# Two weights on ScalarE's DMA queue, and two more products in float32r

### What is the reference?

```python
x = x + zX * lap_feature(x) + zY * lap_sequence(x) + zR * x * (1 - x)   # reflected second differences
x = x + einsum(x, W_subject[id]) + bias[id]                               # one 128x128 matrix per batch row
h = relu(x @ wi.T + 2 * (x @ cia.T) @ cib.T + 2 * (x @ eia[id].T) @ eib[id])
x = x + h @ wo.T + 2 * (h @ coa.T) @ cob.T + 2 * (h @ eoa[id].T) @ eob[id]  # 512 hidden, rank 16 parts
p = softmax(mask(v . tanh(x @ W1 + b1)))
x = x + (p @ x) / count(mask)
```

### Which lines change?

`second` and `w_subject` are issued by ScalarE behind `first`. ScalarE gathers the first eight matrices before it makes `twice` and `bias`; `a1h`/`a1l` are made early. VectorE takes `x1b` of the first quarter behind the second quarter's `x1`. TensorE does all `common_out` first, the wi sum behind `subject_rows(0)`, and `high_products(0)` behind `subject_rows(1)`. `down(1)` becomes `high_down(1)` and `low_down(1)`, between the halves of `high_products(1)`. Step 1's `up` becomes `split_up(1)` with `midh` and `midl`, behind all of step 2's mid products. The core of the diff:

```diff
@@ SyncE
             sp.dma_start(x[0], by_batch(x_t)).then_inc(s["d_x0"], 16)
-            sp.dma_start(second_sb[:], second).then_inc(s["d_second"], 16)
             sp.wait_ge(s["com_zeroed"], 5)
             sp.dma_start(com[0:P:P // COMMON_ROWS], common).then_inc(s["d_common"], 16)
-            sp.dma_start(wsub[:], w_subject).then_inc(s["d_wsub"], 16)
@@ GpSimd
             gather(*helped[3:])
+            pool.wait_ge(s["a1h_ready"], 1)
+            pool.tensor_tensor(a1l[:], win[:, W_IN["a"]], f32(a1h[:]), ALU.subtract).then_inc(s["a1l_ready"], 1)
             add_bias(1)
-            pool.wait_ge(s["d_late"], 16)
-            pool.wait_ge(s["x2l_ready"], 1)
-            grow_by_rate(2)
...
             pool.tensor_tensor(b1l[:], bin_[:], f32(b1h[:]), ALU.subtract).then_inc(s["b1l_ready"], 1)
+            pool.wait_ge(s["d_late"], 16)
+            pool.wait_ge(s["x2l_ready"], 2)
+            grow_by_rate(2)
@@ ScalarE
+            def split_mid(n):
+                act.wait_ge(s["mid_ready"], n + 1)
+                act.copy(midh[:, 0:P * STEPS[n]["n"]], mid[:, step_tokens(STEPS[n])]).then_inc(s["midh_ready"], 1)
...
             act.dma_start(first_sb[:], first).then_inc(s["d_first"], 16)
+            act.dma_start(second_sb[:], second).then_inc(s["d_second"], 16)
+            act.dma_start(wsub[:], w_subject).then_inc(s["d_wsub"], 16)
             act.wait_ge(s["warm_ready"], 1)
             act.activation(warmed[:], warm[:], ACT.Tanh)
-            word = dict(enumerate(load_words(act, 0, 1)))
+            word = dict(enumerate(load_words(act, 0, 2)))
+            act.wait_ge(s["d_wsub"], 16)
+            gather(0, 8)
             act.wait_ge(s["d_common"], 16)
             act.activation(twice[:], com[:, COMMON["wi_a"]], ACT.Copy, scale=ALPHA).then_inc(s["twice_ready"], 1)
             act.wait_ge(s["bias_done"], 1)
             act.copy(bias[:], PS_BIAS[:, 0:B]).then_inc(s["bias_ready"], 1)
-            act.wait_ge(s["d_wsub"], 16)
-            gather(0, 8)
-            word |= dict(enumerate(load_words(act, 1, 2), 1))
             copy_rows(0)
-            gather(8, 11)
+            gather(8, 16)
+            act.wait_ge(s["d_win"], 16)
+            act.copy(a1h[:], win[:, W_IN["a"]]).then_inc(s["a1h_ready"], 1)
             split_wi(0)
             split_wi(1)
-            gather(11, 16)
-            copy_rows(1)
             act.wait_ge(s["d_bin"], 16)
             act.copy(b1h[:], bin_[:]).then_inc(s["b1h_ready"], 1)
+            copy_rows(1)
...
             exp(0)
+            split_mid(1)
             tanh(1)
@@ VectorE
             add_x1(0)
...
-            add_bias(0)
             dve.wait_ge(s["d_x1"], 16)
             inner_neighbours(1)
...
             add_up(1)
+            react_to(1)
+            dve.wait_ge(s["bias_ready"], 1)
+            add_x1(1)
+            add_bias(0)
             high_x2(0)
-            react_to(1)
-            add_x1(1)
             add_x2(0)
...
             add_x2(1)
+            split_x2(1)
             pick_low(0)
             pick_low(1)
-            split_x2(1)
...
             turn(0)
+            split_mid(1)
+            pick_mid(2)
             add_x3(1)
-            pick_mid(2)
@@ TensorE
-            pe.wait_ge(s["twice_ready"], 1)
-            for cols in by_group(K):
-                pe.matmul(PS_WI[:, cols], twice[:], com[:, COMMON["wi_b"]][:, cols], start=not cols.start, stop=False)
             pe.wait_ge(s["across_ready"], 1)
             common_out(0)
+            common_out(1)
+            common_out(2)
+            common_out(3).then_inc(s["wo_done"], 1)
             pe.wait_ge(s["d_x1"], 16)
             second_difference(1)
             pe.wait_ge(s["x1_ready"], 1)
             subject_rows(0, 0, 1)
+            pe.wait_ge(s["twice_ready"], 1)
+            for cols in by_group(K):
+                pe.matmul(PS_WI[:, cols], twice[:], com[:, COMMON["wi_b"]][:, cols], start=not cols.start, stop=False)
             pe.wait_ge(s["d_win"], 16)
-            add_base(0, 1, 2)
+            add_base(0, 1)
             turn_rows(0)
-            add_base(3).then_inc(s["wi_done"], 1)
-            common_out(1)
-            common_out(2)
-            common_out(3).then_inc(s["wo_done"], 1)
-            high_products(0)
+            add_base(2, 3).then_inc(s["wi_done"], 1)
             pe.wait_ge(s["across_ready"], 2)
             pe.wait_ge(s["x1_ready"], 2)
             subject_rows(1, 0, 1)
+            high_products(0, *range(K))
             down(0)
             turn_rows(1)
             rest_products(0)
             low_products(0)
-            down(1)
-            high_products(1)
+            high_down(1)
+            high_products(1, 0, 1)
+            low_down(1)
+            high_products(1, 2, 3)
...
-            to_mid(2, 0)
-            to_mid(2, 1)
-            up(1)
-            to_mid(2, 2)
-            to_mid(2, 3)
+            for k in range(K):
+                to_mid(2, k)
+            split_up(1)
+            to_out(2, 0)
+            to_out(2, 1)
             attend(1)
-            for k in range(K - 1):
-                to_out(2, k)
+            to_out(2, 2)
+            to_out(2, 3)
             score(1)
-            to_out(2, K - 1)
             up(2)
```

More of the change, by code:

```diff
@@ L55 @@
     "near_ready", "along_ready", "second_done", "across_ready", "grow_ready", "rest_ready", "react_ready", "sums_ready",
-    "x1_ready", "x1b_ready",
+    "x1_ready", "x1b_first", "x1b_ready",
     "twice_ready", "bias_done", "bias_ready", "wb_ready", "wb_helped", "y_done", "rows_done", "rows_ready", "expert_ready",
@@ L290, in _ @@
             gather(*helped[3:])
+            pool.wait_ge(s["a1h_ready"], 1)
+            pool.tensor_tensor(a1l[:], win[:, W_IN["a"]], f32(a1h[:]), ALU.subtract).then_inc(s["a1l_ready"], 1)
             add_bias(1)
-            pool.wait_ge(s["d_late"], 16)
-            pool.wait_ge(s["x2l_ready"], 1)
-            grow_by_rate(2)
             pool.wait_ge(s["d_bin"], 16)
             pool.wait_ge(s["b1h_ready"], 1)
+            pool.wait_ge(s["x2l_ready"], 1)
             pool.tensor_tensor(b1l[:], bin_[:], f32(b1h[:]), ALU.subtract).then_inc(s["b1l_ready"], 1)
+            pool.wait_ge(s["d_late"], 16)
+            pool.wait_ge(s["x2l_ready"], 2)
+            grow_by_rate(2)
             pool.wait_ge(s["d_wout"], 16)
@@ L304, in _ @@
             add_bias(2)
-            pool.wait_ge(s["a1h_ready"], 1)
-            pool.tensor_tensor(a1l[:], win[:, W_IN["a"]], f32(a1h[:]), ALU.subtract).then_inc(s["a1l_ready"], 1)
             pool.wait_ge(s["b2h_ready"], 1)
@@ L427, in _ @@
             gather(28, 32)
-            act.copy(a1h[:], win[:, W_IN["a"]]).then_inc(s["a1h_ready"], 1)
             act.copy(b2h[:], wout[:, W_OUT["b"]]).then_inc(s["b2h_ready"], 1)
@@ L432, in _ @@
             split_x2(1)
-            act.wait_ge(s["mid_ready"], 1)
-            act.copy(midh[:], mid[:, 0:T]).then_inc(s["midh_ready"], 1)
+            split_mid(0)
             split_low(2)
@@ L509, in add_bias @@
                 bs = batches(i)
-                dve.wait_ge(s["bias_ready"], 1)
                 dve.wait_ge(s["x1_ready"], i + 1)
-                dve.tensor_tensor(x1b[:, bs], x1[:, bs], over_batch(bias[:, bs]), ALU.add).then_inc(s["x1b_ready"], 1)
+                dve.tensor_tensor(x1b[:, bs], x1[:, bs], over_batch(bias[:, bs]), ALU.add).then_inc(s["x1b_first"], 1)
             def high_x2(i):
                 dve.wait_ge(s["y_done"], i + 1)
-                dve.wait_ge(s["x1b_ready"], i + 1)
+                dve.wait_ge(s["x1b_ready" if i else "x1b_first"], 1)
                 dve.tensor_tensor(by_batch(x2h[:, tokens(i)]), by_batch(PS_Y[i][:, 0:P * PARTS[i][1]]),
@@ L531, in add_last_x2 @@
                     dve.wait_ge(s["y_done"], 3)
-                    dve.wait_ge(s["x1b_ready"], 3)
+                    dve.wait_ge(s["x1b_ready"], 2)
                 dve.tensor_tensor(by_batch(x2[:, ts]), by_batch(PS_Y[2][:, w * h:w * (h + 1)]), x1b[:, bs], ALU.add)\
@@ L574, in pick_mid, with split_mid @@
                                   over_batch(expert[:, bs]), ALU.mult).then_inc(s["mid_ready"], 1)
+            def split_mid(n):
+                w = P * STEPS[n]["n"]
+                dve.wait_ge(s["midh_ready"], n + 1)
+                dve.tensor_tensor(midl[:, 0:w], mid[:, step_tokens(STEPS[n])], f32(midh[:, 0:w]), ALU.subtract)\
+                    .then_inc(s["midl_ready"], 1)
             def add_x3(n):
@@ L703, in _ @@
             split_x2(2)
-            dve.wait_ge(s["midh_ready"], 1)
-            dve.tensor_tensor(midl[:], mid[:, 0:T], f32(midh[:]), ALU.subtract).then_inc(s["midl_ready"], 1)
+            split_mid(0)
             pick_low(2)
@@ L822, in base, with high_down, low_down @@
                 return PS_HID[K * c + k][:, cols], wih[:, ks], wil[:, ks], x2h[:, ts], x2l[:, ts], cols.start == 0, False
-            def high_down():
+            def high_down(i):
                 pe.wait_ge(s["a1h_ready"], 1)
```

(25 more changed lines are left out.)

### What does the profiler show before the change?

The page is one execution under the profiler, slowest core; times in us unless marked ns, Lnnn a source line. Parts: engine busy times, 40 slices in busy tenths (PEclk is TensorE's granted clock), DMA queues, the critical chain, the costliest instruction groups (busy, mean ns, idle before and its releaser), DMA issues.

```text
span 48.5 us, 1195 instructions
## 1 busy us (share of the span) xinstructions
PE 44.4 (92%) x388; PEld 38.0 (78%) x388; DVE 33.4 (69%) x89; ACT 23.6 (49%) x76; POOL 18.9 (39%) x37
## 2 busy tenths in 40 slices
PE   3999999999999999999999999999999999899400
PEld 3999897968999888887686788588999989769200
DVE  2339899998869599999649999392756351656600
ACT  0910475755199989950408240657590020547400
POOL 5219369966952802504999920000004200050000
PEclk9999999999999999999999999999999999999999
DMA  0598999920000000000000000000000000000191
GB/s 0 88 230 257 380 357 380 407 109 21 0 7 0 0 0 0 0 0 0 7 7 0 0 0 0 0 0 14 0 0 0 0 0 0 0 0 14 51 337 45
DMA packets 1910, 3.28 MB, mean 68 GB/s; under 512 B 224, under 2 KB 1120, under 8 KB 1904
## 3 DMA queue, kind: packets, MB, share of 16 engines
q1 hardware_dynamic: 1616, 2.99, 18.4%
q10 hardware_dynamic: 288, 0.22, 1.4%
HBM read 2.69 MB, written 0.52 MB: 66 GB/s over the span
## 4 chain that ended last, share of the span: by engine, by line
PE 90%; DVE 2%; issue 1%; ACT 1%; DVEq 1%
PE bank L747 15%; PE bank L748 14%; PE bank L755 12%; PE bank L760 8%; PE bank L793 5%; PE bank L768 5%; PE bank L997 4%; PE bank L813 3%; PE bank L1012 2%; PE bank L855 2%; PE bank L868 2%; PE bank L780 2%; PE bank L965 2%; PE bank L862 2%; PE bank L802 2%; PE bank L950 2%
## 5 line engine op out<-in xcount | busy, mean ns | idle before, releaser
L566 DVE SCALAR_TENSOR_TENSOR hl<-bank,hh 128x512 fp32r<-128x512 f32 x8 | 5.3, 687 | 2.2 <-ACT hh L361 2.2
L361 ACT ACTIVATE hh<-bank 128x512 fp32r<-128x512 f32 x8 | 4.8, 600 | 3.2 <-PE bank L755 3.0
L336 ACT COPY wb<-wsub 128x128 f32 x26 | 6.0, 300 | 0.6 <-DMA wsub<-w_subject 0.6
L269 POOL TENSOR_TENSOR part<-e,rden 128x128 f32<-128x128 f32 (+1 forms) x2 | 0.7, 348 | 13.6 <-DVE rden L626 13.6
L760 PE MATMUL bank<-const-float32-0.0 128*128 128x128 f32 x16 | 3.9, 423 | 0.8 <-PEq L1173 0.8
L760 PEld LDWEIGHTS bank<-const-float32-0.0 128*128 128x128 f32 x16 | 3.6, 330 | 0.7 <-issue 0.7
L747 PE MATMUL bank<-hh,woh 128*128 128x256 f32 (+1 forms) x12 | 4.0, 336 | 0.0
L747 PE MATMUL bank<-hh,a2h 128*128 128x256 f32 (+1 forms) x12 | 4.0, 333 | 0.0
L755 PE MATMUL bank<-hl,woh 128*128 128x256 f32 (+1 forms) x12 | 3.8, 320 | 0.0
L748 PE MATMUL bank<-hh,wol 128*128 128x256 f32 (+1 forms) x12 | 3.8, 319 | 0.0
L748 PE MATMUL bank<-hh,a2l 128*128 128x256 f32 (+1 forms) x12 | 3.8, 318 | 0.0
(11 more groups left out here) (144 smaller groups left out, 125.4 us busy)
## 6 DMA issues: line engine op xcount, KB each, us to landing
wout<-w_out SPq DMA_DIRECT2D x1, 576.0 KB, 6.6
wsub<-w_subject SPq DMA_DIRECT2D x1, 512.0 KB, 3.9
win<-w_in SPq DMA_DIRECT2D x1, 320.0 KB, 4.2
bin_<-b_in SPq DMA_DIRECT2D x1, 256.0 KB, 5.5
late_sb<-late SPq DMA_DIRECT2D x1, 256.0 KB, 5.6
out<-res SPq DMA_DIRECT2D x1, 256.0 KB, 2.2
x_sb<-x_next SPq DMA_DIRECT2D x1, 192.0 KB, 3.8
pin<-pool_in SPq DMA_DIRECT2D x1, 146.0 KB, 6.5
```

The costliest lines, as they stand in the source:

```text
L336: act.copy(wb[:, b], wsub[:, bass.ds(at, D)]).then_inc(s["wb_ready"], 1)
L361: act.activation(hh[:, c, k], PS_HID[K * c + k][:], ACT.Relu).then_inc(s["hh_ready"], 1)
L566: dve.scalar_tensor_tensor(out=hl[:, c, k], in0=PS_HID[K * c + k][:], scalar=0.0, in1=f32(hh[:, c, k]), op0=ALU.max, op1=ALU.subtract).the ...
```

### What were the times without the change?

| | before |
|---|---|
| median of 3 runs | 50.16 us (49.92 to 50.51) |
| profiled execution, its own time | 50.4 us |
| its span in the profile | 48.5 us |
| granted TensorE clock | 1.0 throughout |
| TensorE busy / weight loads | 44.4 us (92%) / 38.0 us (78%) |
| VectorE / ScalarE / GpSimd busy | 33.4 (69%) / 23.6 (49%) / 18.9 us (39%) |
| chain that ended last | TensorE 90%, VectorE 2%, ScalarE 1% |
| w_subject, 512 KB | 3.9 us from issue to landing |
| x_next, 192 KB | 3.8 us |
| w_in, 320 KB | 4.2 us |
| common, 88 KB | 3.4 us |

### What was predicted before the run?

TensorE was taken to bound the kernel almost throughout, VectorE to set the pace from 6.8 to 13 us. 50.16 - 0.25 (front) - 0.12 (rank product) - 0.08 (up product) - 0.1 (attend's gap) = 49.6, set to 49.7 us, range 49.1 to 50.4.

### What happened to the run time?

Change in run time: +1.7%.

| | before | changed |
|---|---|---|
| median, 6 runs each | 50.25 us (49.92 to 50.62) | 51.64 us (51.05 to 52.32) |
| ratio, 95% interval | | 1.017 (1.011 to 1.023) |
| profiled execution / its span | 50.4 / 48.5 us | 51.21 / 49.4 us |
| `common` landed (issue + time) | 1.63 + 3.4 = 5.0 us | 1.61 + 4.7 = 6.3 us |
| `w_subject` landed | 2.23 + 3.9 = 6.1 | 1.66 + 5.3 = 7.0 |

The account below looks back on a forecast made before the run.

Parts of the forecast that it names:

- The step that failed: Front: w_subject off SyncE's queue lets x_next and w_in issue some 0.57 us earlier, gathers begin up to 0.6 us sooner.
- the rest of the front: From 6.8 to 13 us: second quarter's `x1` 0.6 to 1.0 us sooner, most given back; 0.25 us counted for the front.
- `x1b` leaves the chain: Front, VectorE: `x1b` of 0.55 us no longer precedes the second quarter's `x1`, which should come 0.6 to 1.0 us sooner.
- TensorE's sum for `wi`: Front: `twice` and `bias` come behind five gathers, so TensorE starts this sum about 2 us later and `wih` no sooner.
- The two float32r products: Rank product and step 1's up product, each split into three float32r products: 0.12 us and 0.08 us saved.
- Step 1's up product: Step 1 on TensorE: 0.44 us becomes three float32r products of 0.12 each, 0.08 us saved.
- the second quarter's rank product: Float32 product of 256 columns: loads occupied 0.52 us, three float32r products take 0.40, 0.12 us saved.
- The gap of 0.1 us before attend: Step 1: with the up product behind all four mid products, attend no longer waits about 0.1 us.
- 0.18 was forecast: Behind the front: 0.08 us from step 1's up product and 0.1 us from attend's old gap.
- The counter-case: Front: w_subject slows `common`, late `bias` holds VectorE, TensorE idles 0.6 us more: 50.7 us; slower by over 1%: 0.13.
- Its detail that VectorE would wait for `bias`: Front, in the slower case: the late `bias` holds VectorE before `x1`; no size of its own.

### Why was the prediction wrong?

The prediction was 49.7 us (49.1 to 50.4); measured 51.64 against 50.25 us. The main cause is the move of w_subject to ScalarE's queue, which made everything that the first work needs land later. With both transfers put back on SyncE's queue and all else of the change left in, the kernel took 50.60 us beside 50.37. With only the two transfers moved, in the old order, it took 50.07 to 52.80 us, median 52.01 of ten; three of the ten lay within the range of the kernel before. Moving the small matrix alone cost nothing (50.40 us, median of ten), so w_subject makes the difference.

**The step that failed: with w_subject on its own queue, x_next and w_in would be issued 0.57 us earlier and the gathers would begin up to 0.6 us sooner; with the rest of the front this was to gain 0.25 us.** The front lost 1.00 us instead: TensorE's late second differences, which end it, started at 16.16 instead of 15.16 us. The issues came earlier, the landings later: w_subject at 7.0 instead of 6.1 us, x_next 7.3 instead of 6.65, w_in 8.1 instead of 7.5, and common, 88 KB that had nothing large on another queue before, 6.3 instead of 5.0. The prediction added issue times and kept each transfer's old length; the lengths were those of transfers that followed one another on one queue. The total had not gained either: the first five slices of the page's GB/s row sum to (118 + 162 + 238 + 328) x 1.235 us = 1,045 KB by 6.2 us, against (88 + 230 + 257 + 380) x 1.21 = 1,156 KB by 6.1 before. "DMA: Bandwidth & Descriptors" of the Trainium skill, under "Issuing engines are not separate DMA queues", says that transfers of different issuers run on the same 16 engines and interleave, and that issuing on several engines saves only the time to initiate them. The trace agrees: 0.57 us of issue were saved and the bytes moved came no sooner; beside it common landed 1.3 us later. With x_next and everything behind it held back, w_subject still took 4.9 us from issue and common 4.4, so by this one run it is chiefly these two that slow each other.

**A cost that the sum did not have: TensorE's rate around its wait.** TensorE waited 1.58 us for common. Filling that wait with five more products of zeros took the changed kernel from 51.64 (51.05 to 52.32) to 51.11 us (50.76 to 51.46), and the kernel with the transfers alone from a median of 52.01 to 51.31. In the kernel with x_next held back, the loads behind such a wait ran at half rate, 1.83 us instead of 0.97 for eight, and stayed slow until about 13 us; they had been slow ahead of the wait too, so what this trace shows is a full rate that came late and not one that was lost. The profiled run of the changed kernel, at 51.21 us, has the wait and full rate behind it, so its whole loss is landings and order. That the executions above 51.5 ran at half rate for longer is inferred, not seen; if so, about 0.5 of the 1.39 us is this.

**`x1b` leaves the chain, so the second quarter's `x1` was to come 0.6 to 1.0 us sooner: half right.** With the transfers back on SyncE's queue, `x1` started at 9.69 instead of 10.20, 0.51 sooner. VectorE stood 0.51 us for GpSimd's `rest`, which sits behind three gathers; the prediction followed VectorE's queue and not GpSimd's. The price was larger than assumed: `x2h` of the first quarter came at 10.95 instead of 9.41, TensorE waited 0.70 us, and with the float32r rank product already in, the front ended 0.36 us later (15.52) instead of 0.25 + 0.12 sooner. TensorE's sum for `wi`, forecast about 2 us later, started at 7.92 instead of 5.51 there, and at 8.72 in the changed kernel. That 0.36 us is of one profile each; with only the small matrix moved, one profile's front ended 0.40 us late and the median did not move. Neither `x1b` nor ScalarE's order was put back by itself, so how the order's share divides stays open.

**The two float32r products: each shorter as forecast, the gain around them smaller.** Step 1's up product took 0.36 us instead of 0.44, as forecast. In the changed kernel the second quarter's rank product takes (14.62 - 14.39) + (14.97 - 14.85) = 0.35 us of loads' start to start, against 13.57 - 13.13 = 0.44: 0.09 saved of 0.12. The 0.12 compared busy lengths, 0.52 and 0.40, which overlap between instructions; starts give the smaller figure. The gap of 0.1 us before attend (step 1's attention scores) was not saved: 0.33 us from the load before it to attend's first, 40.60 to 40.93, as in the kernel before (38.94 to 39.27). From the late second differences on, the gain was 0.06 to 0.1 us where 0.18 was forecast. Put alone on the kernel before, the two products made it no faster: 50.71 us beside 50.27 at best, where TensorE stood 0.34 us for the low half that the new rank product needs; in the changed kernel that stall is absent.

**The counter-case was the right one, too small.** It named w_subject slowing common and TensorE idling 0.6 us more, at 50.7 us; a loss of over 1% had a chance of 0.13. TensorE waited 1.58 us where it had not waited before. Its detail that VectorE would wait for `bias` did not come: `bias` was ready at 8.6 us, `x1` started at 10.34.

### What carries over to other kernels?

Before moving a large transfer to another queue, ask which small early ones it then runs beside: here 512 KB moved 0.6 us forward in issue pushed 88 KB back by 1.3 us, and TensorE's first real work hung on the 88 KB. Landing times measured on one queue do not carry over to two. When the front of a kernel gets an idle stretch on TensorE, time several executions and not one, and try filling the stretch before blaming its length alone. And when an operation moves on one engine, read the other engines' orders for what it waits for next.

### What did the runs show of the hardware that was not expected?

- VectorE's subtraction of two SBUF tiles, 128x256, took 0.41 us alone, 0.90 when it began 0.67 us into a GpSimd subtraction of 1.29 us, and 1.50 when it began 0.05 us into one of 1.27. Each time it ended 0.28 us behind GpSimd's. The kernel with the two float32r products alone took 51.36 us with the longer overlap, and 50.71 with GpSimd's order changed. "SBUF — State Buffer" of the Trainium skill, under "Who interferes with whom", says that a VectorE instruction with two SBUF inputs contends with a GpSimd one that reads SBUF; the traces agree, and TensorE's stall for this subtraction was 0.94 us in the one and 0.34 in the other. VectorE's sums with one input in PSUM kept 0.41 us beside the same GpSimd work.
- The half rate of TensorE (1.83 us instead of 0.97 for eight loads of one form) stood in a stretch whose granted clock reads 1.00. The length of the same loads shows the rate, the column did not. The kernel before has it too, before about 5 us: 0.97 us for four loads at 3.68, 0.52 for the same four at 6.68. When full rate came differed between executions: by about 4 us in the changed kernel's profile, at about 5 in that of before, about 6.4 with the two products alone, about 13 with x_next held back.
- One queue's landings vary by execution too: common took 3.3 to 4.0 us in five profiles with w_subject behind it, 4.1 to 4.7 in five with w_subject on the other queue. The two groups nearly touch, so one profile of each would not have settled it; the means are 3.5 and 4.4 us.
